# Graph network with edge ranking: row side comparisons from VectorE to GpSimd, and five more last normalisations with them

**Profile.** One profiled execution on the slowest core, in us unless ns is written; L12 is line 12 of the kernel. 1 busy time (PEld: TensorE's weight loads), 2 busy tenths in 40 slices (PEclk: granted clock), 3 DMA queues, 4 the chain that ended last, 5 costly groups with the idle time before them and its releaser, 6 DMA issues.

```text
span 1752.5 us, 26011 instructions
## 1 busy us (share of the span) xinstructions
PE 1626.5 (93%) x6887; PEld 898.3 (51%) x6887; DVE 1676.4 (96%) x5738; ACT 1498.5 (86%) x3187; POOL 995.1 (57%) x1018
## 2 busy tenths in 40 slices
PE   5999998999999999969999999999899999999994
PEld 3555555444444444435555555555587654545542
DVE  7999999999999999979999999999989999999984
ACT  4777776999999999968888999899999988999982
POOL 0012111788777777757727764774777777533324
PEclk8999999999999999999999999999989999999997
DMA  6111210111112211285444553544455332211100
GB/s 151 49 49 49 61 43 31 58 48 49 50 61 62 62 61 50 69 221 148 136 110 126 149 139 89 148 139 118 125 141 134 100 97 71 55 42 39 47 17 24
DMA packets 161496, 149.72 MB, mean 85 GB/s; under 512 B 64065, under 2 KB 118668, under 8 KB 161222
## 3 DMA queue, kind: packets, MB, share of 16 engines
q1 hardware_dynamic: 130822, 105.15, 20.6%
q0 software_dynamic: 28944, 42.25, 9.4%
q10 hardware_dynamic: 1584, 0.66, 0.1%
HBM read 92.11 MB, written 56.31 MB: 85 GB/s over the span
## 4 chain that ended last, share of the span: by engine, by line
DVE 49%; POOL 23%; issue 11%; PE 7%; ACT 5%; DMA 3%; SPq 2%; POOLq 0%; DVEq 0%; ACTq 0%
DVE EL L1262 7%; DVE EL L1265 7%; POOL G L713 6%; POOL sorted_rows L682 6%; POOL masks L698 5%; DVE EL L1255 5%; POOL row_buf L708 4%; DVE X L1144 4%; DVE X L1134 3%; PE bank L979 3%; DVE stats L1134 3%; DVE bank L1262 2%; DVE mv L1139 2%; ACT EL L799 2%; DVE S L1233 2%
## 5 line engine op out<-in xcount | busy, mean ns | idle before, releaser
L979 PE MATMUL bank<-EL,wT 128*128 128x512 f32 x1476 | 782.3, 629 | 36.4 <-DVE EL L1265 24.5
L799 ACT ACTIVATE EL<-EL 128x512 f32<-128x512 f32 x984 | 599.9, 631 | 34.9 <-DVE EL L1255 28.1
L792 ACT ACTIVATE EL<-bank 128x512 f32<-128x512 f32 x492 | 290.6, 594 | 89.6 <-PE bank L979 75.8
L979 PEld LDWEIGHTS bank<-EL,wT 128*128 128x128 f32 x1476 | 237.1, 190 | 242.9 <-issue 134.2
L713 POOL DMA_INDIRECT G<-totals,meta x300 | 302.0, 1007 | 98.0 <-issue 90.5
L790 ACT ACTIVATE EL<-bank,cols 128x512 f32<-128x512 f32 x492 | 328.8, 684 | 32.5 <-PE bank L979 22.6
L1265 DVE SCALAR_TENSOR_TENSOR EL<-EL,bank 128x512 f32<-128x512 f32 x492 | 326.7, 671 | 16.2 <-ACT EL L799 15.3
L1262 DVE SCALAR_TENSOR_TENSOR EL<-bank,cols,EL 128x512 f32<-128x512 f32 x369 | 268.5, 736 | 6.2 <-ACT EL L799 5.7
L723 POOL TENSOR_SCALAR S<-S,mv,rs 128x128 f32<-128x128 f32 x100 | 86.6, 875 | 251.0 <-ACT rs L826 250.7
L1255 DVE TENSOR_SCALAR EL<-EL 128x512 f32<-128x512 f32 x492 | 206.1, 434 | 4.8 <-ACT EL L790 4.2
L966 PE MATMUL bank<-gate_diag,S 128*128 128x128 f32 x984 | 205.7, 291 | 0.0
(11 more groups left out here) (176 smaller groups left out, 2598.9 us busy)
## 6 DMA issues: line engine op xcount, KB each, us to landing
X<-in_x SPq DMA_DIRECT2D x98, 256.0 KB, 2.8
out<-S SPq DMA_DIRECT2D x98, 256.0 KB, 2.4
totals<-G SPq DMA_DIRECT2D x75, 256.0 KB
G<-sorted_src SPq DMA_DIRECT2D x1, 6400.0 KB, 20.8
row_buf<-sorted_src SPq DMA_DIRECT2D x25, 256.0 KB, 3.4
X<-totals SPq DMA_DIRECT2D x25, 256.0 KB, 2.9
row_buf<-in_src SPq DMA_DIRECT2D x24, 256.0 KB, 3.3
G<-totals,meta POOLq DMA_INDIRECT x300
```

The lines of the kernel that those rows point to most:

```text
L792: act.activation(EL[c], bank[:, site_bank(arg, k), :], ACT.Exp).then_inc(act_done[c], 1)
L799: act.activation(EL[c], EL[c], ACT.Ln, bias=1.0).then_inc(act_done[c], 1)
L979: pe.matmul(bank[:, to, :], wT[:, w_at, :], EL[c], start=False, stop=True, skip_group_check=True).then_inc(pe_done[c], 1)
```

**Old kernel.**

| what | us |
|---|---|
| median of 3 runs | 1753.09 (1749.31 to 1757.89) |
| profiled execution, its time | 1754.28 |
| profiled execution, its span | 1752.5 |
| VectorE (DVE) busy | 1676.4, 96% |
| TensorE (PE) busy | 1626.5, 93% |
| ScalarE (ACT) busy | 1498.5, 86% |
| GpSimd (POOL) busy | 995.1, 57% |
| first table lookup on GpSimd starts at | 308.55 |
| the chain of waits that ended last | VectorE 49%, GpSimd 23%, issue 11%, TensorE 7%, ScalarE 5% |

**Computes.**

```python
def spmm(x):
    msgs = edge_val[:, None] * x[edge_col]
    return jax.ops.segment_sum(msgs, edge_row, num_segments=n)      # three times, summed
x = _layernorm(x + lightgcn(x))
# the dense network, at each node; sp is softplus
g = f_ij @ Wg.T
u = sp(sp(x) @ Wi.T + bi)
u = u + segment_sum(sp(sp(x)[idx_j] @ Wj.T + bj) * g, idx_i)
for k in range(3):
    h = sp(sp(u) @ W1[k].T + b1[k])
    u = u + h @ W2[k].T + b2[k]
out = _layernorm(x + gate * sp(x) + sp(u) @ Wv.T + bv)
```

**Change tried.** The shift that extracts the upper byte of the source number is dropped: the comparisons read byte 1 of each 4-byte integer in place, with a stride of four bytes. The two comparisons of a group of 512 edges with the partition's number (`row hot`) run on GpSimd in place of VectorE. The last normalisation of groups 25 to 29 runs on GpSimd too, as that of groups 0 to 24 did before. The planner is given other assumed durations, a shorter lag of the ranking tasks and of the row loads. What waited for the shift waits for the comparisons.

```diff
+        upper_digit = row_buf[:].bitcast(mybir.dt.uint8).rearrange("p (e b) -> p e b", b=4)[:, :, 1]
-        hi_row = [carve(GW, I32) for _ in range(2)]
...
         def norm_at(i):
-            return "pool" if i < 25 else "dve"
+            return "pool" if i < 30 else "dve"
...
-                "hot rows": (1.21, 1.29),
+                "hot rows": (0.81, 0.89), "hot rows pool": (1.8, 2.0),
...
-        PAYLOAD_DUE, PAYLOAD_LAG, WIDE_DUE, WIDE_LAG = 13, 4.0, 10, 8.0
-        RANK_DUE, RANK_LAG, MSG_DUE, MSG_LAG = 10, 1.6, 805, 9.2
+        PAYLOAD_DUE, PAYLOAD_LAG, WIDE_DUE, WIDE_LAG = 13, 4.0, 10, 5.2
+        RANK_DUE, RANK_LAG, MSG_DUE, MSG_LAG = 10, 1.3, 805, 9.2
...
-                task("dve", "row hot", g, "hot rows", ..., ("dve", "row hot", g - 1) if g else None)
+                task("pool", "row hot", g, "hot rows pool", ..., ("pool", "row hot", g - 1) if g else None)
...
                 elif op == "rows wide":
                     if arg > 1:
-                        sp.wait_ge(hi_split, arg - 1)
+                        sp.wait_ge(onehotT_ready, arg - 1)
...
+                elif op == "row hot":                       # on GpSimd
+                    g = arg
+                    if g == 0:
+                        pool.wait_ge(iotas, 6)
+                    pool.wait_ge(row_bcast[g % 2], 16 * (g // 2 + 1))
+                    if g > 1:
+                        pool.wait_ge(place_psum, (g - 1) * TPG)
+                    for c in range(2):
+                        last = pool.tensor_scalar(oh_hiT[g % 2][c], upper_digit[:, four(g)], hi_no[:, c:c + 1], None, ALU.is_equal)
+                    last.then_inc(onehotT_ready, 1)
...
-                elif op == "row hot":                       # on VectorE
-                    g = arg
-                    dve.wait_ge(row_bcast[g % 2], 16 * (g // 2 + 1))
-                    if g > 1:
-                        dve.wait_ge(place_psum, (g - 1) * TPG)
-                    dve.tensor_scalar(hi_row[g % 2], src_rows[:, four(g)], 8, None, ALU.logical_shift_right).then_inc(hi_split, 1)
-                    dve.wait_ge(hi_split, g + 1)
-                    for c in range(2):
-                        last = dve.tensor_scalar(oh_hiT[g % 2][c], hi_row[g % 2], hi_no[:, c:c + 1], None, ALU.is_equal)
-                    last.then_inc(onehotT_ready, 1)
...
                 elif op == "rank":
                     g, j = arg // TPG, arg % TPG
+                    if j == 0:
+                        dve.wait_ge(onehotT_ready, g + 1)
```

More of the change, by code:

```diff
@@ L195, in gnn_kernel @@
         offs_read = sem("offs_read")
-        link_sem, hi_split, places_added = sem("link"), sem("hi_split"), sem("places_added")
+        link_sem, places_added = sem("link"), sem("places_added")
         srcT_ready, wg_zeroed = sem("srcT_ready"), sem("wg_zeroed")
@@ L262, in gnn_kernel @@
                 "lin bias": (1.375, 1.58), "y": (2.30, 2.53), "products": (0.89, 1.12), "products bias": (1.40, 1.63), "hot four": (1.57, 1.65),
-                "count": (0.88, 1.2), "scan": (2.2, 2.3), "offsets": (0.5, 0.7), "table": (3.5, 3.6), "hot one": (0.39, 0.47), "hot rows": (1.21, 1.29),
+                "count": (0.88, 1.2), "scan": (2.2, 2.3), "offsets": (0.5, 0.7), "table": (3.5, 3.6), "hot one": (0.39, 0.47), "hot rows": (0.81, 0.89), "hot rows pool": (1.8, 2.0),
                 "cum": (0.22, 0.5), "place": (0.86, 1.03), "rank": (0.62, 0.70), "pos": (0.08, 0.16), "near": (2.4, 2.5), "copy four": (1.01, 1.13),
@@ L371, in rank_tasks @@
             for g in range(EG):
-                task("dve", "row hot", g, "hot rows", RANK_DUE + g * TPG * RANK_LAG, ("sp", "rows wide", g), ("pe", "place", (g - 1) * TPG - 1) if g > 1 else None, ("dve", "row hot", g - 1) if g else None)
+                task("pool", "row hot", g, "hot rows pool", RANK_DUE + g * TPG * RANK_LAG, ("sp", "rows wide", g), ("pe", "place", (g - 1) * TPG - 1) if g > 1 else None, ("pool", "row hot", g - 1) if g else None)
                 for j in range(TPG):
@@ L378, in rank_tasks @@
                     task("pe", "cum", t, "cum", RANK_DUE + t * RANK_LAG, ("act", "cum copy", t), ("dve", "tile hot", t))
-                    task("pe", "place", t, "place", RANK_DUE + t * RANK_LAG, ("dve", "row hot", g), ("pe", "cum", t), ("pe", "place", t - 1) if t else None, takes=("place", t))
+                    task("pe", "place", t, "place", RANK_DUE + t * RANK_LAG, ("pool", "row hot", g), ("pe", "cum", t), ("pe", "place", t - 1) if t else None, takes=("place", t))
                     task("dve", "rank", t, "rank", RANK_DUE + t * RANK_LAG, ("pe", "place", t), ("dve", "tile hot", t), ("dve", "pos", g - 1) if g else None,
@@ L442, in gnn_kernel @@
         for g in range(EG):
-            task("sp", "rows wide", g, "rows wide", WIDE_DUE + g * WIDE_LAG, ("dve", "row hot", g - 2) if g > 1 else None, ("sp", "rows wide", g - 1) if g else None)
+            task("sp", "rows wide", g, "rows wide", WIDE_DUE + g * WIDE_LAG, ("pool", "row hot", g - 2) if g > 1 else None, ("sp", "rows wide", g - 1) if g else None)
             task("sp", "payload in", g, "payload in", PAYLOAD_DUE + g * PAYLOAD_LAG)
```

**Forecast.** VectorE was taken to bound the ranking: 41 us removed was the ceiling, GpSimd's lookup chain would gain 35 less 18, or 17 us. Taking 30 us between them gave 1723 us, range 1702 to 1746.

**After the run.** New time over old: 0.994, so faster.

The changed kernel took 1744.2 us (median of 17 runs, 1736.09 to 1750.64), the kernel before 1755.3 us in the runs beside it. The ratio is 0.994 with a 95% interval of 0.9926 to 0.9954: 0.6% faster, some 11 us, where 30 had been forecast. The time lies within the range of the prediction; the gain is about a third of the forecast one.

What follows compares the result with a forecast made beforehand.

Steps and rivals of the forecast that it cites:

- the bounds of 0.6 to 3.6 us: Row side comparisons on GpSimd: each of 512 bytes priced between about 0.6 and 3.6 us, scaled by elements from other instructions.
- The way to slower that the prediction named: GpSimd's byte comparisons at twice the upper bound, 14 us a group: ranking ends some 90 us later, half hidden, 1795 us; slower 0.08.
- The direction: Whole kernel: faster with chance 0.82, within half a per cent 0.10, slower 0.08.
- the prediction's own ceiling of 41: VectorE: 25 shifts, 50 comparisons and 20 normalisations removed, 10.4 + 24.3 + 6.7 = 41 us, the most that could be gained.
- "off the path": GpSimd in the ranking: 50 comparisons, 178 us at most, beside 42 us of normalisations, fit its 247 us of idle time.
- The term of 24.3 us: VectorE in the ranking: 50 comparisons of 0.486 us each removed, 24.3 us of the 41.
- waits on TensorE: Ranking: TensorE is 96% busy, so part of what VectorE gives turns into waits for it; no separate size given.
- five normalisations among GpSimd's table lookups: GpSimd after the ranking: 20 times 0.89 us puts 18 us between lookups, leaving that chain a gain of 17 us.

**Why the prediction was wrong in size.**

**The main cause.** The change took 41 us of instructions off VectorE, the busiest engine, and VectorE's busy time fell by only 18.6 us: the 50 comparisons, now on GpSimd, lengthened the VectorE instructions beside them by 20.8 us in all, nearly the 24.3 us that they had cost on VectorE. So the kernel got faster by 11 us and not by 30. With the shift already gone and all else as before, moving the 50 comparisons (21.8 us of VectorE's time) lowered VectorE's busy time by 2.8 us and the kernel's time not at all: 1752.4 us against 1752.2. Twice the comparisons on GpSimd, with no instruction added to VectorE, raised VectorE's busy time by 13.1 us and the time by 12 us, to 1756.3 us; the table lookups that follow the ranking went 10 us later with it. The size is not the same in every plan. With the change's shorter lags and its 30 groups normalised on GpSimd, the kernel with the comparisons on VectorE took 1760.2 us against 1744.2, so there the move did gain 16 us: 9.2 us of busy time, and idle time whose cause is open. That the comparisons on GpSimd cost VectorE busy time is shown; that every microsecond of it is lost at the end of the kernel is not.

**What was right.** VectorE is the engine that bounds the ranking: in the changed kernel it is busy 206.0 of 206 us from 44 to 250 us. GpSimd held the new work: 1.63 us for a comparison, inside the bounds of 0.6 to 3.6 us, and it still sat idle 70.4 us waiting for TensorE before them. The way to slower that the prediction named, comparisons of 7 us each, did not come (its sum, half of 90 us on 1753 us, is 1798 and not 1795). The direction was right. The time, 1744.2 us, lay in the range of 1702 to 1746 us, but that owes more to the width of the range than to the sum: its lower end is 51 us below the kernel before, beyond the prediction's own ceiling of 41.

**The step that failed.** The sum took 25 shifts, 50 comparisons and 20 normalisations off VectorE, 10.4 + 24.3 + 6.7 = 41 us, and put the comparisons "off the path" because GpSimd's idle time held them. They are off the path of GpSimd's queue; they are not free for VectorE. Beside a byte comparison, VectorE's own bf16 comparison took 429 ns on average and not 274, its cap 588 and not 414, its rank 420 and not 338. All such excess is 20.8 us, 0.42 us for each comparison moved, against 0.486 us saved. The term of 24.3 us was worth 2.8 us of busy time with the due dates of before, and 9.2 us with those of the change. A sign of it stood in the trace of the kernel before, where VectorE's normalisation of X took 377 ns on average beside one on GpSimd and 336 with GpSimd idle.

**What GpSimd disturbs, and what not.** Lengthened are comparisons, caps and normalisations, which have one tensor input and go from SBUF to SBUF, and the rank, which has two inputs in SBUF. Not lengthened are an instruction with one input in PSUM and one in SBUF, 738 ns beside a comparison and 740 alone, and the statistics of a tile, 275 and 273, though they too have one input in SBUF. The Trainium skill, SBUF — State Buffer, "SBUF: two separate sides", names two kinds that share a pair of ports with GpSimd: VectorE's instructions in a performance mode that uses two ports, and, while GpSimd reads SBUF, those with two SBUF inputs. The trace agrees for the rank, 420 ns beside a comparison and 338 alone; that the comparisons, caps and normalisations ran in such a mode, and the statistics not, would fit, but the trace does not show modes. That section also says that whoever starts first holds the pair for its whole instruction; here a GpSimd comparison lasts 1.59 us in the median, the second of a pair starts 1.54 to 1.75 us after the first, and the longest excess seen on VectorE was 434 ns for the bf16 comparison, 465 for the cap and 439 for the rank. The measurement decides: on this kernel VectorE waits a part of the other instruction, not all of it.

**The losses that the prediction did name.** The prediction took 11 us off its 41 for waits on TensorE and for five normalisations among GpSimd's table lookups. The waits did not come: VectorE had no pause from 44 to 250 us. The lookups did start 33 us earlier, and the last scatter after them, which puts an edge in its sorted place, only 11.4 us earlier, so the normalisations did delay that chain. But they did not cost the kernel time: with 25 groups on GpSimd in place of 30, the last scatter started 14.7 us earlier still, and the kernel took 1748.0 us, longer than the 1744.2 of the change. What counted was the work that VectorE got back, 4.9 us of busy time. In the kernel before, the same five groups on GpSimd freed only 1.9 us of VectorE's busy time and cost about 0.2% (1760.3 us). Its lookups start late, which may be why; no run shows it.

**Where the 11 us come from, part by part.** Edits added one after another, times and VectorE's busy time:

```
kernel                                          us        VectorE busy   idle
before                                          1755.3    1676.4         76.1
shift dropped, bytes read in place              1752.2    1667.0         83.0
+ comparisons on GpSimd                         1752.4    1664.2         86.0
+ shorter lags of the planner                   1748.0    1662.7         82.1
+ five more groups normalised on GpSimd         1744.2    1657.8         81.1
```

The last step is just clear of the intervals (0.9973, 0.9956 to 0.9990, against 0.994, 0.9926 to 0.9954); that of the planner's lags is not (0.9985, 0.9973 to 0.9996, against 0.9973). It is these lags that bring the ranking forward, the lookups starting at 305.1 us without them and at 275.5 with them. Another order of the edits would share out the gain otherwise: added last, the comparisons bring 9.2 us of busy time.

**What stays open.** VectorE's busy time does not foretell the kernel's time well. Of six further kernels whose time had been worked out from it, two took about what it gave, the one with the comparisons doubled (1756.3 us) and the one with 25 groups in place of 30 (1748.0 us), and four did not. VectorE's idle time changes by up to 16 us from plan to plan. Dropping the shift freed 9.4 us, and 6.9 us of them came back as idle time. With the comparisons back on VectorE but the change's lags and 30 groups, busy time rose by 9.2 us and idle time by 10.9, and the kernel took 1760.2 us. Of the 10.9 us, 7.7 lie in short waits from 800 to 1200 us, where the planner had made another order and where TensorE's granted clock fell to 0.95 in one stretch of 100 us that has 1.00 in the changed kernel; which decision of the planner costs it, and what part the clock has, was not tried.

**What to carry to other kernels.**

Before moving an instruction from VectorE to GpSimd, price it on both engines: what VectorE saves, less what the GpSimd instruction adds to the VectorE instructions that run beside it; here 0.49 us saved and 0.42 us given back for each, and with that one edit 2.8 or 9.2 us of busy time kept out of 22, by the plan around it. Look for it in the mean and the maximum of the neighbours, since the medians did not move. An instruction dropped altogether frees its time without that price (the 10.4 us of shifts gave 9.4 us of busy time), but in a kernel of fixed orders even that reaches the end only where the plan leaves no new wait behind it: here 2 to 3 us of it did.

**What the runs showed of the hardware that was not expected.**

- A GpSimd comparison of 512 bytes into f32 (1.59 us in the median) lengthened VectorE's instructions beside it by up to about 0.45 us each, whatever their own length: 274 to 708, 335 to 774, 414 to 879 ns. GpSimd's normalisation of 128 elements lengthened the cap from 414 to 457 ns on average, 600 at most.
- GpSimd itself lost little in the meeting: its comparison took 1554 ns at least, 1586 in the median and 1920 at most, beside a VectorE that hardly paused.
- VectorE compares every fourth byte of a row at the price of whole 4-byte integers, 475 against 486 ns for 512 elements.
